# Second expert weights held in SBUF, float32 decay rows, and another spread of 23 expert tiles over 16 chunks

**Profiler page.** One profiled execution on the slowest core, in us unless ns is written; L12 is line 12 of the kernel. 1 busy time (PEld: TensorE's weight loads), 2 busy tenths in 40 slices (PEclk: granted clock), 3 DMA queues, 4 the chain that ended last, 5 costly groups with the idle time before them and its releaser, 6 DMA issues.

```text
span 157.2 us, 3070 instructions
## 1 busy us (share of the span) xinstructions
PE 133.1 (85%) x987; PEld 103.1 (66%) x987; DVE 108.8 (69%) x319; ACT 81.0 (52%) x198; POOL 69.3 (44%) x97
## 2 busy tenths in 40 slices
PE   6999979468959989958997998639999997999990
PEld 2459526123347888837895878529898986987870
DVE  0886895999555977474579385630887976698873
ACT  3198474878969855425362553222635845381400
POOL 7647992002760575706373535440655525162000
PEclk9999999999999999999999999975899999999997
DMA  4900005938921477495648582683446550016344
GB/s 128 320 0 2 0 0 208 306 120 202 255 59 21 149 225 229 71 320 165 242 119 269 145 233 76 131 290 122 154 120 181 187 170 32 17 38 192 80 133 133
DMA packets 18880, 22.97 MB, mean 146 GB/s; under 512 B 2064, under 2 KB 11344, under 8 KB 18864
## 3 DMA queue, kind: packets, MB, share of 16 engines
q1 hardware_dynamic: 15008, 17.66, 37.2%
q0 software_dynamic: 1744, 4.07, 9.0%
q10 hardware_dynamic: 2112, 1.05, 2.4%
HBM read 19.13 MB, written 3.64 MB: 145 GB/s over the span
## 4 chain that ended last, share of the span: by engine, by line
PE 43%; DMA 26%; DVE 20%; ACT 4%; issue 4%; SPq 2%; DVEq 0%; POOLq 0%
DMA w_t<-w 18%; PE pair_a L446 9%; PE bank L455 9%; DMA xg<-xn_rows,tok_in 5%; DMA xs<-x 3%; PE bank L503 3%; PE pair_b L486 2%; PE pair_a L389 2%; PE bank L357 2%; DVE cv L1117 2%; DVE L L1146 2%; PE bank L499 2%; PE bank L351 2%; DVE bn L896 2%; PE pair_b L542 2%
## 5 line engine op out<-in xcount | busy, mean ns | idle before, releaser
L854 POOL DMA_INDIRECT f_rows<-f_t,tok_out x23 | 23.2, 1010 | 45.8 <-ACT f_t L718 45.8
L849 POOL DMA_INDIRECT xg<-xn_rows,tok_in x23 | 23.4, 1016 | 21.2 <-DVE tok_out L1132 13.5
L446 PE MATMUL pair_a<-xgT,w_t 128*128 128x128 f32 x184 | 26.1, 287 | 5.0 <-DMA w_t<-w 4.5
L446 PEld LDWEIGHTS pair_a<-xgT,w_t 128*128 128x128 f32 x184 | 23.6, 197 | 9.6 <-DMA w_t<-w 6.8
L455 PE MATMUL bank<-w_t,hT 128*128 128x128 f32 x184 | 26.3, 287 | 0.0
L455 PEld LDWEIGHTS bank<-w_t,hT 128*128 128x128 f32 x184 | 23.3, 198 | 1.9 <-issue 1.9
L711 ACT ACTIVATE hT<-pair_a 128x512 f32<-128x512 f32 x23 | 13.7, 596 | 18.0 <-PE pair_a L446 17.9
L1117 DVE SCALAR_TENSOR_TENSOR cv<-bank,half_w,cv 128x384 f32<-128x384 f32 (+3 forms) x30 | 19.3, 643 | 4.2 <-ACT cv L667 3.4
L707 ACT ACTIVATE xgT<-pair_a 128x128 f32<-128x128 f32 x23 | 6.3, 277 | 26.2 <-PE pair_a L440 26.2
L1146 DVE TENSOR_TENSOR L<-L,pair_b 128x512 f32<-128x512 f32 x15 | 10.3, 685 | 13.7 <-PE pair_b L475 13.6
L701 ACT ACTIVATE x_w<-x_dt,sm 128x64 f32<-128x64 f32 x60 | 15.8, 342 | 0.4 <-DVE x_dt L1139 0.4
(11 more groups left out here) (212 smaller groups left out, 263.0 us busy)
## 6 DMA issues: line engine op xcount, KB each, us to landing
w_t<-w SPq DMA_DIRECT2D x46, 256.0 KB, 4.8
late_k<-ec_rows SPq DMA_DIRECT2D x5, 256.0 KB, 10.9
xn_rows<-xn POOLq DMA_DIRECT2D x1, 1024.0 KB, 7.1
ecum<-ec_rows SPq DMA_DIRECT2D x4, 256.0 KB, 5.9
out<-xn SPq DMA_DIRECT2D x4, 256.0 KB, 2.2
xs<-x SPq DMA_DIRECT2D x2, 256.0 KB, 3.8
xs<-x ACTq DMA_DIRECT2D x2, 256.0 KB, 4.3
L<-f_rows SPq DMA_DIRECT2D x2, 256.0 KB, 4.1
```

What stands on the lines that cost most here:

```text
L446: ins = mm(bank[j % 2][:, h * P:(h + 1) * P], w1_t[:, j % 4, h * P:(h + 1) * P], xgT[:, j % 3, :], start=True, stop=True)
L849: g.indirect_dma_start(xg[:, j % 4, :], None, xn_rows, bass.IndirectOffsetOnAxis(tok_in[:, j:j + 1], 0))\
L854: g.indirect_dma_start(f_rows, bass.IndirectOffsetOnAxis(tok_out[:, j:j + 1], 0), f_t[:, j % 4, :], None)\
```

**Timings so far.**

| what | value |
|---|---|
| median of 3 runs | 161.32 us (159.16 to 165.41) |
| the profiled execution: its time, its span | 158.88 us, 157.2 us |
| granted TensorE clock, mean | 0.973 |
| PE / PEld / DVE / ACT / POOL busy | 85% / 66% / 69% / 52% / 44% |
| DMA w_t<-w in the chain that ended last | 18% of the span |
| HBM read, written | 19.13 MB, 3.64 MB |
| loads of w1 and w2 | 46 of 256 KB, 4.8 us to landing (median) |

**Computes.**

```python
xn = layernorm(x)
# branch s: Mamba-like scan, 4 heads of 64, state 128
proj = rms(xn) @ in_proj_w.T            # z, x_ssm, B, C, dt
x_conv = silu(causal_conv4(x_ssm)); dt = softplus(dt_raw + dt_bias)
h_t = h_(t-1) * exp(-exp(A_log) * dt_t) + (dt_t * x_t) B_t ;  y_t = h_t C_t
s = xn + ((y + D * x_conv) * silu(z)) @ out_proj_w.T
# branch g: mixture of 8 experts, one expert per token
e(t) = argmax(xn @ Wg + bg)
g = silu(gelu(xn @ W1[e]) @ W2[e])      # W1[e] 128x512, W2[e] 512x128
out = x + s * g
```

**Modification.**

1. All of w2 (2 MB) is loaded once, in two DMAs of the SyncE queue right after the first constants. Per tile only w1 is loaded, and its load waits for the hidden products (h_ps) of the tile three before, not for its back products. TensorE finds the expert's slice of w2 by a register: the experts of six tiles are packed into one integer on VectorE, TensorE loads the four integers into registers once and takes the three bits out for each tile.
2. The rows for the decay matrices are no longer split into three bfloat16 parts. They are copied once in float32, and seg_l and seg_r are float32; two heads of seg_r are made on ScalarE, two on VectorE, and seg_l on GpSimd. The products at L431 become float32.
3. Order: gates(3) and two of the key products go ahead of the decay matrices, the first conv inputs behind the token inversion, and the first conv taps on VectorE behind the token numbers. late_k is loaded in one DMA, behind ec_rows and all of ecum, before the loop.
4. Two expert tiles beside each of chunks 0 to 10, and one beside chunk 11.
5. To make room, several buffers share memory (decay in state, decay_8 in f_t, seg_r in L, rows and seg_l in hT, wT and w_bc in x_w).

```diff
-TILES = [3] + [2] * 10 + [0] * 5
+TILES = [2] * 11 + [1] + [0] * 4
-ROWS_AT = (6, 8, 10, 12, 14)
+KEY_BANK = (6, 7, 2, 2)
+WORD = 6
+WORDS = (NJ + WORD - 1) // WORD
-        w2_t = sb("w2_t", [P, 4, HC * D])
+        w2_s = sb("w2_s", [P, E * HC * D])
...
+            for k in range(2):
+                at = slice(k * E * HC * D // 2, (k + 1) * E * HC * D // 2)
+                sp.dma_start(w2_s[:, at], w2[:, at]).then_inc(load_w2, 16)
+
+            def load_w1(j):
                 e = sp.value_load(te[0:1, j:j + 1], min_val=0, max_val=E - 1)
...
+            sp.dma_start(late_k[:], bc(ec_rows.rearrange("(h n) t -> h (n t)", h=NH)[:, LATE * P:].unsqueeze(0),
+                                       [P, NH, LATE_TOKENS])).then_inc(late_in, 16)
             for j in range(4, NJ):
-                sp.wait_ge(f_ps, j - 3)
-                load_experts(j)
-                if j == 5:
-                    rows_of(2)
-                if j in ROWS_AT:
-                    late_rows(ROWS_AT.index(j))
+                sp.wait_ge(h_ps, j - 3)
+                load_w1(j)
...
-            pe.wait_ge(z_done, 1)
-            gates(2)
-            conv_inputs(0, 0, 6)
+            for g in range(2, NG):
+                pe.wait_ge(z_done, g - 1)
+                gates(g)
...
-            pe.wait_ge(z_done, 2)
-            gates(3)
-            conv_inputs(0, 1, 7)
+            for g in range(2):
+                read_keys(g)
...
+                expert[j] = pe.snap((word[j // WORD] >> 3 * (j % WORD)) & (E - 1) * HID, min_val=0, max_val=(E - 1) * HID)
...
-                    ins = mm(bank[3][:, 0:D], hT[:, j % 2, h, :], w2_t[:, j % 4, h * D:(h + 1) * D],
+                    ins = mm(bank[3][:, 0:D], hT[:, j % 2, h, :], w2_s[:, bass.ds(expert[j] + h * D, D)],
...
+            pe.wait_ge(words_done, 1)
+            word = [pe.value_load(words[0:1, k:k + 1], min_val=0, max_val=(E ** WORD - 1) * HID) for k in range(WORDS)]
             pe.wait_ge(z_done, 4)
             pe.wait_ge(bf_ready, 5)
-            pe.wait_ge(seg_done, NH + 1)
+            pe.wait_ge(seg_act, 2)
+            pe.wait_ge(seg_dve, 2)
+            pe.wait_ge(seg_pool, 1)
             log_decays(0)
-            read_keys(0)
+            read_keys(2)
...
+            for h in range(2):
+                pe.wait_ge(v_done, h + 1)
+                conv_inputs(0, h, 6 + h)
             log_decays(1)
...
-            a(part[:, 0, :], bank[2], ACT.Copy).then_inc(part_done, 1)
-            act.wait_ge(less_done, 1)
-            a(part[:, 1, :], less[:], ACT.Copy).then_inc(part_done, 1)
...
+            for h in range(2):
+
+                a(seg_r[:, :, h, :], rows.rearrange("p (k t) -> p k t", k=NG), ACT.Identity, scale=end_h[:, 1, h:h + 1],
+                  bias=end_h[:, 0, h:h + 1]).then_inc(seg_act, 1)
...
+            g.tensor_scalar(seg_l, rows, end_s[:, 0:1], end_s[:, 1:2], ALU.mult, ALU.add).then_inc(seg_pool, 1)
...
+            v.tensor_copy(rows, bank[2]).then_inc(rows_copied, 1)
...
-            dve.wait_ge(parts_done, 1)
-            v.tensor_scalar(seg_l[:], part[:, 0, :], end_s[:, 0:1], end_s[:, 1:2], ALU.mult, ALU.add).then_inc(seg_done, 1)
-            for h in range(NH):
-                v.tensor_scalar(seg_r[:, :, h, :], part[:, 0, :].rearrange("p (k t) -> p k t", k=NG), end_h[:, 1, h:h + 1], end_h[:, 0, h:h + 1],
-                                ALU.mult, ALU.add).then_inc(seg_done, 1)
+            dve.wait_ge(rows_copied, 1)
+            for h in (2, 3):
+                v.tensor_scalar(seg_r[:, :, h, :], rows.rearrange("p (k t) -> p k t", k=NG), end_h[:, 1, h:h + 1], end_h[:, 0, h:h + 1],
+                                ALU.mult, ALU.add).then_inc(seg_dve, 1)
...
-            conv_taps(0, 0)
             dve.wait_ge(inv_ps, 1)
...
+            conv_taps(0, 0)
             conv_taps(0, 1)
```

More of the change, by code:

```diff
@@ L120, in mamba_moe @@
         w1_t = sb("w1_t", [P, 4, HID])
-        w2_t = sb("w2_t", [P, 4, HC * D])
-        wT = sb("wT", [P, 2, D])
-        w_bc = sb("w_bc", [P, D])
+        w2_s = sb("w2_s", [P, E * HC * D])
         xs = sb("xs", [P, NT, D])
@@ L133, in mamba_moe @@
         neg_a = sb("neg_a", [P, NH])
-        decay = sb("decay", [P, NT * NH])
-        decay_h = sb("decay_h", [P, NT * NH])
-        decay_8 = sb("decay_8", [P, NT * NH, 8])
         ecT = sb("ecT", [NT * NH, P])
[L141 to L144, removed]
+        ends = sb("ends", [P, 2, NH, 4])
         end_h = sb("end_h", [P, 2, NH])
         end_s = sb("end_s", [P, 2])
-        later = sb("later", [P, 2])
-        seg_l = sb("seg_l", [P, NG * P], BF16)
-        seg_r = sb("seg_r", [P, NG, NH, P], BF16)
         ecum = sb("ecum", [P, 2, LATE * P])
@@ L154, in mamba_moe @@
         L = sb("L", [P, NT * NH, P])
+        seg_r = L[:, (NT - 4) * NH:, :].rearrange("p (k h) t -> p k h t", h=NH)
         r_y = sb("r_y", [P, 8 * NT * E])
@@ L162, in mamba_moe @@
         n_e = sb("n_e", [P, 8, E])
-        tiles_cmp = sb("tiles_cmp", [P, E, NT])
-        te_cmp = sb("te_cmp", [P, NJ, E])
         te_f = sb("te_f", [P, NJ])
         te = sb("te", [P, NJ], I32)
+        powers = sb("powers", [P, WORDS, WORD])
+        te_w = sb("te_w", [P, WORDS, WORD])
+        word_f = sb("word_f", [P, WORDS])
+        words = sb("words", [P, WORDS], I32)
         slot_f = sb("slot_f", [P, NT])
@@ L184, in mamba_moe @@
         x_w = sb("x_w", [P, 4, DI])
+        wT = x_w[:, 0, :].rearrange("p (h d) -> p h d", h=2)
+        w_bc = x_w[:, 1, 0:D]
         state = sb("state", [P, 2, DI])
+        decay, decay_h = (state[:, 0, k * NT * NH:(k + 1) * NT * NH] for k in range(2))
         state_d = sb("state_d", [P, DI])
         yo = sb("yo", [P, 2, 2, P])
+        tiles_cmp = yo[:, 0, 0, :].rearrange("p (e t) -> p e t", e=E)
+        te_cmp = yo[:, 1, :, :].rearrange("p h t -> p (h t)")[:, 0:NJ * E].rearrange("p (j e) -> p j e", e=E)
         xg = sb("xg", [P, 4, D])
@@ L191, in mamba_moe @@
         hT = sb("hT", [P, 2, HC, P])
+        rows, seg_l = (hT[:, k, :, :].rearrange("p c t -> p (c t)") for k in range(2))
         f_t = sb("f_t", [P, 4, D])
+        decay_8 = f_t[:].rearrange("p a d -> p (a d)").rearrange("p (k c) -> p k c", c=8)
         f_all = L[:, 0:NT, :]
@@ L218, in mamba_moe @@
         a_exp, abs_done, e_done, log_decay_done = sem("a_exp"), sem("abs_done"), sem("e_done"), sem("log_decay_done")
-        cum_ps, cum_exp, ecT_done, rows_ps, part_done, less_done, parts_done, ends_done, seg_done = (
-            sem(n) for n in ("cum_ps", "cum_exp", "ecT_done", "rows_ps", "part_done", "less_done", "parts_done", "ends_done", "seg_done"))
+        cum_ps, cum_exp, ecT_done, rows_ps, rows_copied, ends_done, seg_act, seg_dve, seg_pool = (
+            sem(n) for n in ("cum_ps", "cum_exp", "ecT_done", "rows_ps", "rows_copied", "ends_done", "seg_act", "seg_dve", "seg_pool"))
         seg_ps, L_done = sem("seg_ps"), sem("L_done")
@@ L228, in mamba_moe @@
         w_loaded = [sem(f"w_loaded{i}") for i in range(4)]
+        load_w2, powers_ready, words_done = sem("load_w2"), sem("powers_ready"), sem("words_done")
         scattered = [sem(f"scattered{i}") for i in range(4)]
@@ L279, in _ @@
             sp.dma_start(wo[:].rearrange("p c d -> p (c d)"), w_out).then_inc(load_wo, 16)
-            def load_experts(j):
+            for k in range(2):
+                at = slice(k * E * HC * D // 2, (k + 1) * E * HC * D // 2)
+                sp.dma_start(w2_s[:, at], w2[:, at]).then_inc(load_w2, 16)
+            def load_w1(j):
                 e = sp.value_load(te[0:1, j:j + 1], min_val=0, max_val=E - 1)
-                sp.dma_start(w1_t[:, j % 4, :], w1[bass.ds(e, 1), :, :].rearrange("e p n -> p (e n)"))\
-                    .then_inc(w_loaded[j % 4], 16)
-                sp.dma_start(w2_t[:, j % 4, :], w2[:, bass.ds(e * (HC * D), HC * D)]).then_inc(w_loaded[j % 4], 16)
+                sp.dma_start(w1_t[:, j % 4, :], w1[bass.ds(e, 1), :, :].rearrange("e p n -> p (e n)")).then_inc(w_loaded[j % 4], 16)
             sp.wait_ge(te_done, 1)
-            for j in range(2):
-                load_experts(j)
+            load_w1(0)
+            load_w1(1)
             sp.wait_ge(ecT_done, 1)
             sp.dma_start(ec_rows, ecT[:]).then_inc(ec_stored, 16)
+            load_w1(2)
+            load_w1(3)
+            sp.wait_ge(ec_stored, 16)
             ec_heads = ec_rows.rearrange("(q b n) t -> b q (n t)", q=2, b=2)
-            def rows_of(n):
+            for n in range(3):
                 at = slice(n * GP, min((n + 1) * GP, LATE * P))
@@ L299, in rows_of @@
                                  bc(ec_heads[half, :, at].unsqueeze(0), [HD, 2, at.stop - at.start])).then_inc(ecum_in[n], 16)
[L301 to L310, removed]
-            for j in range(4, NJ):
-                sp.wait_ge(f_ps, j - 3)
-                load_experts(j)
-                if j == 5:
-                    rows_of(2)
-                if j in ROWS_AT:
-                    late_rows(ROWS_AT.index(j))
```

(105 more changed lines are left out.)

**Outcome.** Faster: a run takes 7.1% less time than it did.

The changed kernel takes 149.16 us (median of 4 runs, 147.6 to 149.43), the kernel before 163.12 us in the same comparison (4 runs, 159.16 to 165.41). The ratio is 0.929, 95% interval 0.914 to 0.944: faster. A run more than 1.5% above the fastest of its kernel is left out of every ratio here, so that of the kernel before only the runs of 159.16 and 161.32 us count in this one. The profiled execution took 149.22 us with a span of 147.5 us.

A forecast was written before the change was run, and what follows sets the result against it. TensorE was taken to bound the loop, except for late weights; 7.5 us net off the loop and 0.5 us off the prologue gave 158.88 - 8 = 151 us, stated as 152.5 us because before runs lie higher, range 147.5 to 158.

The forecast's parts named there:

- the three stretches: Main loop: matmul row idle for 2.55, 1.26 and 4.63 us, 8.4 us together, with DMA near 0.6 to 0.7 busy.
- TensorE sets the pace of the loop except for waits on late weights: Main loop: TensorE bounds it, except where it waits 8.4 us for weights that the SyncE queue brings late.
- a lowered clock worth 2.7 us: Main loop, behind the longest idle stretch: granted clock 0.78 for 12.3 us, 9.6 us at full clock, another 2.7 us.
- These waits go because fewer bytes of weights are loaded, they are asked for earlier, and late_k leaves the loop: Main loop: 256 KB of weights per tile in place of 512; nearly all three waits and the lost clock go, 11 us.
- 3.5 us of waits and register work stay in the loop: Main loop: remaining waits, other gather waits and TensorE's register work per tile take 3.5 us; net 7.5 us gained.
- The prologue gains 0.5 us: Prologue: sooner token numbers and no bfloat16 splitting, against gates(3) put ahead and costlier float32 products; 0.5 us gained.
- The token numbers did come sooner: Prologue: token numbers come sooner, as three taps of 0.75 us leave their path.
- the float32 growth: Prologue, decay matrix products: four rounds grow from 1.6 to some 4 us, filling TensorE's wait for a 7.16 us first gather.
- The register work and late_k delaying the first gather by 3 us could make it slower, 165 us: Loop and first gather: strongest way to be slower, eating the 11 us, about 165 us; chance of slower 0.06.
- The register half: Main loop: register arithmetic and addressed operands stall TensorE's queue by half a microsecond in each of 23 tiles, 11.5 us.
- The gather half: Before the loop: the late_k load delays the first gather by 3 us.
- 151 us for an execution like the profiled one: Whole kernel: the sum, 158.88 - 8 = 151 us, for an execution like the profiled one.

**Why the prediction was right about the time, and where its steps missed.**

**The main cause.** In the kernel before, five replicated loads of late_k (256 KB each) and the last part of ecum were issued in the SyncE queue between the weights of the loop, and while they were under way weights and gathers landed late. Moving these loads ahead of the loop, and nothing else, brought the kernel before from 159.22 to 149.50 us (ratio 0.943, interval 0.936 to 0.950), nearly the whole gain. Halved weights were not needed for it: with the whole change kept but w2 loaded for each tile again the kernel took 149.18 us on the same chip, and its loop took 90.32 us, as the changed kernel's did, though DMA moved 156 GB/s in place of 101. But the gain has a second way: with late_k and the last part of ecum put back into the loop and the rest of the change kept, four runs took 148.6 to 151.5 us. So each half of the change, the loads moved or the weights halved and asked for earlier (with the rest), removes most of the waits alone, and the two gains do not add up.

**What the kernel before shows of it.** In the loop the three long steps of its chain name the weights. Rows of the chain (start us, us):

```profile
64.61 9.49 DMA w_t<-w
...
78.66 7.99 DMA w_t<-w
...
94.43 11.21 DMA w_t<-w
```

TensorE's own waits tell more. In the loop of the kernel before it waited for weights and, nearly as long, for gathers, which have another queue (us in total, times, longest):

```profile
PE pair_a L446 <- DMA w_t<-w: 4.5, 5, 1.7
PE pair_a L440 <- DMA xg<-xn_rows,tok_in: 4.0, 3, 2.1
```

The DMA view of the first of the three stretches, 64.6 to 74.1 us, gives the busy tenths and the rate in 40 slices, and what was issued with its median us to landing:

```profile
DMA  4654724422556799999999999988983242228943
GB/s 82 106 58 78 60 65 69 71 69 58 153 175 229 250 334 403 390 375 397 403 373 360 375 354 410 341 328 330 328 254 125 101 93 97 91 86 192 192 162 119
...
w_t<-w SPq DMA_DIRECT2D x5, 256.0 KB, 6.1
late_k<-ec_rows SPq DMA_DIRECT2D x1, 256.0 KB, 10.9
f_rows<-f_t,tok_out POOLq DMA_INDIRECT x3, 8.5
xg<-xn_rows,tok_in POOLq DMA_INDIRECT x2, 7.2
```

For the first 2.4 us the engines moved under 110 GB/s at a busy share near a half, then for some 3.6 us 328 to 410 GB/s. The load of weights issued at 64.61 us landed at 74.10; ahead of it in the queue stood a load of late_k issued at 59.01 us, and no load of late_k took under 10.0 us. A contiguous 256 KB of weights took 2.8 us to land in the changed kernel, where nothing stood ahead of it; the 256 KB of late_k, read from a few rows and repeated over 128 partitions, took 10.9 us. The waits were not a lack of bandwidth over the loop, whose DMA share was 0.52 before and 0.53 in the run with w2 per tile that did not wait. The Trainium skill says in "DMA: Bandwidth & Descriptors", section "Queues, rings and completion order", that each DMA engine consumes the descriptors of a queue in ring order; the trace fits this, as weights took up to 11.2 us to land with late_k in their queue inside the loop and at most 4.3 us with it moved ahead. The same section says that an engine takes turns between queues, a packet at a time; the gathers, which have another queue, were slowed too, to a median of 6.6 us against 3.8 us with late_k moved. So it is shown that these loads, standing in the loop, make the waits of the kernel before. Whether they hold the others up by their place in the queue or by their share of the engines is not shown, as no run issued them in the loop from another queue.

**Point by point.**

- *TensorE sets the pace of the loop except for waits on late weights, worth about 8.4 us, and a lowered clock worth 2.7 us.* The stretches and their size are right, a little small: idle time in the loop (47.85 to 151.80 us before, 51.84 to 142.16 us after) fell from 10.7 to 1.8 us, and busy time by 4.8 us, of which the clock is the 2.7 us and the rest was not assigned. The name of the wait is half right: of the 8.5 us that TensorE waited for DMA in the loop 4.5 were for weights and 4.0 for gathers.
- *These waits go because fewer bytes of weights are loaded, they are asked for earlier, and late_k leaves the loop.* They went: in the loop of the changed kernel TensorE waited for no DMA. The three were taken together, with the bytes in front, and their shares were left open. Moving late_k and the last part of ecum alone was enough, and the rest of the change without that move was nearly enough.
- *3.5 us of waits and register work stay in the loop.* This term was mis-sized: 1.8 us of idle time is left, and the register work left no mark. The kernel before with late_k moved, which has no register work, was idle 2.0 us in its loop. TensorE was busy 88.50 us in the loop both with the register-addressed w2 and with plain addresses. The net gain of the loop was 13.6 us, not 7.5.
- *The prologue gains 0.5 us.* This step failed: it lost 4.0 us, in two parts. TensorE's granted clock was 0.56 and 0.58 between 16 and 20 us, near 1.2 GHz, the lower of its two levels, in a stretch where it was 1.00 before: four products of the gates took 3.21 us in place of 1.72, and all that follows came 1.8 us later. With late_k back in the loop, in a run whose clock did not fall there, the same prologue ended 1.8 us sooner (50.05 us). The other 2.2 us are the float32 products: with the rows of the decay matrices in bfloat16 again, and the clock fallen as well, the loop started 2.3 us earlier and the kernel took 2.2 us less on the same chip. The rest of the new order came out even: that start, 49.54 us, lies 1.7 us behind the 47.85 us of the kernel before, about what the clock cost. The splitting into three parts had taken 2.8 us of the chain and one copy of 0.69 us stands in its place, while the last group of gate products takes 1.72 us where one conv input had taken 0.86, and two conv inputs (1.81 us) now stand between the token inversion and the second round. The token numbers did come sooner (first gather issued at 37.1 against 38.2 us, in spite of the clock). I had counted the float32 growth, but put it into time in which TensorE waited; in fact each round of products alternates with two exponentials of 1.02 us on ScalarE, through the same two pairs of banks, so a longer round delays the next exponential.
- *The register work and late_k delaying the first gather by 3 us could make it slower, 165 us.* The register half didn't appear. The gather half came out in the old prologue: in the kernel before with late_k moved ahead as five DMAs, the gather that the loop's start waited for landed at 48.35 us against 45.33, 3.0 us later. In the changed kernel it cost nothing, as the float32 rounds lasted longer than the gathers: with late_k back in the loop the prologue ended sooner only by the 1.8 us of the clock.
- *151 us for an execution like the profiled one.* It was 149.22. An error of -4.5 us in the prologue (0.5 gained, 4.0 lost) and one of +6.1 us in the loop nearly cancel: that the time came out so well is luck, as both terms of the sum were off.

**What stays open.** The fall of the clock in the prologue: three of the four runs of the changed kernel had a mean clock of 0.983 and took 149.1 to 149.4 us, the fourth had 0.996 and took 147.6. The early 2 MB load of w2 is not its cause, since the changed kernel without that load, with w2 loaded for each tile, had it too (0.80 and 0.50 in the windows from 16 and from 18 us). Nor is the new prologue: the kernel before with late_k moved ahead in one DMA had it (0.50 and 0.72), and the changed kernel with late_k back in the loop did not (1.00 and 1.00). So 1.8 of the 4.0 us may come and go from run to run. Whether late_k or the last part of ecum weighed more was not tried apart, nor were the halved weights and the earlier requests for them. The spread of the expert tiles was not tested alone; the loops of the changed kernel and of the kernel before with late_k moved, 90.3 and 90.9 us, differ by 0.6 us with all other parts of the change in the difference.

**What to carry to other kernels.**

A chain that names a DMA names the one that came late, not the one that made it late: look at what was queued ahead of it, at what else TensorE waited for (here gathers for 4.0 us beside weights for 4.5), compare the maximum of its landing time with its minimum, and compare the landing times of its neighbours per KB. A slow replicated load costs least where nobody waits behind it, so try first to issue it before the loop; it took here a move of a few lines and no more memory, and gave as much as keeping 2 MB of weights in SBUF. It is not free there: it can put back the gathers that the loop's start waits for, by 3.0 us in the kernel before. And when two remedies go in together, take each out alone: here either was nearly enough. Before counting longer products as hidden in idle time, check whether that time belongs to a ping-pong with another engine.

**What the hardware showed that I had not expected.**

- The replicating loads of late_k were slow by something other than their bytes: 256 KB of late_k took 10.9 us (median of five), and 1,280 KB of it in one DMA 10.7 us, against 2.8 us for 256 KB of weights. Both forms took about the same time, though one carries five times as much. Both come in 512 pieces, of 512 and of 2,560 bytes; ecum, also repeated over partitions but in 128 pieces of 2,048 bytes, took 5.8 us for 256 KB. That points at the number of pieces, but no run changed it alone.
- Four float32 products of 32 rows and 512 columns still run side by side on TensorE: a round of four took 1.1 us in the chain of the changed kernel (0.70 + 0.41), where the four bfloat16 ones of the kernel before took 0.4 us and a single float32 product of 128 rows 1.03 us.
- Taking the moving operand's address from a register, four times for each of 23 tiles, left no measurable trace in the loop: TensorE was busy 88.50 us in it with them and without.
